# Projecting three pairs of sequences in one go, and filter tiles over all partitions, in a state-space stage

## The chip, the cores and the metric

The kernel runs on one core of a Trainium2 chip, as one launch. The metric is the device time of that launch in microseconds (us). The kernel before took 2997.39 us, the median of three runs (2995.61 to 3007.63).

## The reference, cut to what matters

The model has four levels of residual layers over an input of 8 sequences, 256 positions and 128 features, all float32. Two layers are touched by the change. The first is the state-space layer of level 2. Its recurrence is linear and does not depend on the input, so the kernel computes it as a causal filter of 256 taps for each of 256 channels:

```python
x_proj = x @ w_in + b_in
gate = jax.nn.sigmoid(x @ w_gate + b_gate)

def step(h, xt):
    h = jnp.einsum('cnm,bcm->bcn', A, h) + B_ssm[None] * xt[:, :, None]
    y = jnp.einsum('bcn,cn->bc', h, C_ssm)
    return (h, y)
...
y = ssm_out * gate
return y @ w_out + b_out
```

The second is the gate of the delta-rule layer of level 1, of which one line is moved to another form:

```python
h1 = jax.nn.gelu(gate_in @ mlp1_w.T + mlp1_b)
logits = h1 @ mlp2_w.T + mlp2_b
```

`h1` has 128 features for each of 4 heads and each position, `logits` has 4.

## The kernel before, in words

The 8 sequences are four pairs of 512 positions (4 tiles of 128). Two streams share the core: stream A computes pairs 0 and 2, stream B pairs 1 and 3. A has PSUM banks 0 to 3, B banks 4 to 7, and each has its own region of SBUF. Each layer is a set of programs, one for an engine, which yield a wait before they go on. A planner (class `Weave`, L216) runs all programs against a table of costs and writes out one fixed order of instructions for each engine: of the programs that are ready it takes the one whose wait ends first, with a tie going to stream A. In the eighth to tenth layer it adds a small penalty to the stream that is ahead (`lead`). A planned order is kept on the chip, so an instruction that is late holds up what stands behind it on its engine, of either stream. Work on the state-space filter (`prepare`) has the lowest rank and fills gaps of VectorE and GpSimd.

**The gate of the delta rule** (`gate_sources`). The four products with `mlp1` (`up`) go through a Gelu on ScalarE into `hidden`, named `square` in the trace since it uses that buffer. Then 16 matmuls (`down`) each load a 128x128 tile of `hidden` as weights and stream the 4 columns of `mlp2` past it. VectorE adds the bias and goes on with the softmax. This runs four times, once for each pair.

**The state-space layer** has two parts. `project_channels` runs once for each pair: it normalizes x (VectorE statistics, two small ScalarE functions, a scaling on VectorE), transposes it on TensorE, forms the time-reversed copy (`flip`) as four matmuls, copies both from PSUM (`stream_a` or `stream_b`, and `back`), forms the gate from two 512-column matmuls and a Sigmoid, and forms u from 64 matmuls with 128x32 weights, which VectorE adds to a bias. The results of all pairs lie at the end of A's region, so no pair may write them before A has finished its last layer of phase one (`channels_free`). A runs it for pair 0, then 2, and B for pair 1, then 3.

`state_space` then works through 16 groups of 16 channels. For each, VectorE and ScalarE spread u over block-diagonal tiles, TensorE multiplies them with the filter windows of the group (64 float32 matmuls with 32-column weights, in four column groups of the array), ScalarE copies the result out of PSUM (`y`), and a DMA turns it into `yT`. The windows are Toeplitz rows: partition r holds the filter shifted by r samples, so a window is read from DRAM as overlapping rows of 1 KB. They lie in a ring of 9 slots. The loads of the first nine groups are issued long before the stage; the other seven follow as slots come free. All loads and all 16 moves `yT<-y` are issued by SyncE, the move of a group behind the load of the group nine further on. After group 8 to 15 the first half of channels is gated and projected to the output (`project(k, 0)`, between groups 12 to 15), and the second half at the end.

The blocks of `spread` have to be zero between the written parts; GpSimd clears them when stream B has finished phase one.

Of the kernel before, what the change touches and what calls it, by code (L numbers as in the profile page):

```python
# [9 lines left out]
ALU = mybir.AluOpType  # L10
# [3 lines left out]
P = 128  # L14
BATCHES = 8
# [357 lines left out]
def tile(a, t):  # L373
    return a[:, t * P:(t + 1) * P]
# [918 lines left out]
def delta_rule(m, st, x):  # L1293
# [17 lines left out]
              "down logit low exps floored product_s mix_s osq orms oroot normed_o oturned ocopied out_o summed")  # L1311
# [342 lines left out]
def gate_sources(m, st, x, L, o, a, H, D):  # L1654
# [15 lines left out]
    def vector(ve):  # L1670
# [21 lines left out]
        yield ve.wait_ge(s.down, 1)  # L1692
        ve.tensor_tensor(b.logit[:, :, :], st.ps(0)[:, 0:G * S].rearrange("p (g s) -> p g s", s=S),
# [43 lines left out]
    def scalar(act):  # L1737
# [23 lines left out]
    def tensor(pe):  # L1761
# [22 lines left out]
        mm.then_inc(s.down)  # L1784
# [21 lines left out]
BLOCKS = T // ROWS  # L1806

# [101 lines left out]
def project_channels(m, st, x, k):  # L1909
# [4 lines left out]
    L = Layer(m, NORM + "flipped kept_back u gate")  # L1914
    s = L.s
    a = Arena(m, st.first, st.size)
    n_ = normalize(m, st, L, a, x, st.tok[:, :, :], st.xT[:, :])
    b = a.many(back=[P, TOK])
    o = m.channels
    by_block = lambda bank: st.ps(bank).rearrange("p (j c) -> p j c", j=BLOCKS)  # L1920
    bias = w.s_bin.unsqueeze(1).to_broadcast([P, BLOCKS, CH // FOLD])

    def tensor(pe):
        yield from n_.tensor(pe)
        yield pe.wait_ge(m.load["l2a"], 16)
        for t in range(NT):
            mm = pe.matmul(st.tiles(1)[:, t, :], st.tok[:, t, :], w.flip, start=True, stop=True)
        mm.then_inc(s.flipped)
        yield pe.wait_ge(s.xT, 1)
        for c in range(2):  # L1930
            pe.matmul(st.ps(2 + c), tile(w.s_gate, c), st.xT[:, :], start=True, stop=True).then_inc(s.gate)
        yield pe.wait_ge(s.kept_back, 1)
        for q in range(SEQS):
            for j in range(BLOCKS):
                at = (TPS * q + j // FOLD) * P + (FOLD - 1 - j % FOLD) * ROWS
                for g in range(FOLD):
                    mm = pe.matmul(by_block(q)[ROWS * g:ROWS * g + ROWS, j, :], b.back[:, at:at + ROWS],
                                   w.s_in[:, CH // FOLD * g:CH // FOLD * (g + 1)], start=True, stop=True,
                                   tile_position=(0, ROWS * g), skip_group_check=True)
            mm.then_inc(s.u)  # L1940

    def scalar(act):
        yield from n_.scalar(act)
        yield act.wait_ge(s.flipped, 1)
        act.activation(b.back[:, :], st.ps(1), ACT.Copy).then_inc(s.kept_back)
        yield act.wait_ge(*m.channels_free)
        for c in range(2):
            yield act.wait_ge(s.gate, c + 1)
            act.activation(o.gate[:, c, k, :], st.ps(2 + c), ACT.Sigmoid, bias=w.s_bgate[:, c:c + 1]).then_inc(m.gates)

    def vector(ve):
        yield from n_.vector(ve)
        yield ve.wait_ge(*m.channels_free)
        for q in range(SEQS):
            yield ve.wait_ge(s.u, q + 1)
            ve.tensor_tensor(o.u[:, :, :, SEQS * k + q].rearrange("p c j -> p j c"), by_block(q), bias, ALU.add
                             ).then_inc(m.us)
# [4 lines left out]
def state_space(m, st, every):  # L1962
# [4 lines left out]
    L = Layer(m, "zeroed spread_v spread_a used kept moved_0 moved_1 gated out half biased")  # L1967
    s = L.s
    o = m.channels
    a = Arena(m, m.ring_after, m.ring_after_size)  # L1970
    KEPT, AHEAD = 11, 4
    GROUPS = CH // (FOLD * WINDOWS)
    HALF = GROUPS // 2
    b = a.many(y=[P, KEPT, T], yT=[P, 2, PASSES, TOK], spread=[P, AHEAD, WINDOWS, BLOCKS, FOLD, BATCHES])
# [4 lines left out]
    def load(sp, i):  # L1979
        for g in range(FOLD):  # L1980
            sp.dma_start(m.ring[mine(g), i % SLOTS, :, :], windows(m, g, FOLD * WINDOWS * i, WINDOWS)
                         ).then_inc(m.slots[i % SLOTS], 16)

    def sync(sp):
# [5 lines left out]
        for i in range(GROUPS):  # L1990
            if i + SLOTS < GROUPS:
                yield sp.wait_ge(s.used, i + 1)
                load(sp, i + SLOTS)
            yield sp.wait_ge(s.kept, i + 1)
            rows = b.yT[FOLD * WINDOWS * (i % HALF):FOLD * WINDOWS * (i % HALF + 1), i // HALF, :, :]
            sp.dma_start(rows.rearrange("p k (q t) -> p (k q) t", q=SEQS), b.y[:, i % KEPT, :]
                         ).then_inc(moved[i // HALF], 16)

    def pool(po):
        yield po.wait_ge(*m.after_free)  # L2000
        for i in range(AHEAD):
            po.memset(b.spread[:, i, :, :, :, :], 0.0).then_inc(s.zeroed)

    def spread(e, i, groups, signal):

        yield e.wait_ge(s.zeroed, min(i, AHEAD - 1) + 1)
        if i >= AHEAD:
            yield e.wait_ge(s.used, i - AHEAD + 1)
        for g in groups:
            out_ = b.spread[mine(g), i % AHEAD, :, :, g, :]  # L2010
            u = o.u[mine(g), WINDOWS * i:WINDOWS * i + WINDOWS, :, :]
# [11 lines left out]
    def tensor(pe):  # L2023
        yield pe.wait_ge(m.us, BATCHES)
        yield pe.wait_ge(m.gates, BATCHES)
        for i in range(GROUPS):
            yield pe.wait_ge(m.slots[i % SLOTS], 16 * FOLD * (i // SLOTS + 1))
# [21 lines left out]
    def scalar(act):  # L2049
        yield act.wait_ge(m.us, BATCHES)  # L2050
        for i in range(GROUPS + 1):
            if i < GROUPS:
                yield from spread(act, i, (0, 1), s.spread_a)
            if i:
                yield act.wait_ge(s.used, i)
                if i > KEPT:
                    yield act.wait_ge(s.moved_0, 16 * HALF)
                act.activation(b.y[:, (i - 1) % KEPT, :], out(i - 1), ACT.Copy).then_inc(s.kept)

    def vector(ve):  # L2060
        yield ve.wait_ge(m.load["rows"], 16)
        yield ve.wait_ge(m.us, BATCHES)
# [3 lines left out]
        yield ve.wait_ge(m.gates, BATCHES)  # L2066
# [26 lines left out]
    return L.run(SP=sync, PE=tensor, ACT=scalar, DVE=vector, POOL=pool)  # L2093
# [536 lines left out]
def build(m):  # L2630
# [35 lines left out]
    m.us, m.gates = Signal("us"), Signal("gates")  # L2666
# [4 lines left out]
    for st, pair in ((A, keep.stream_a), (B, keep.stream_b)):  # L2671
        st.two, st.xT = pair, pair[:, 1, :]
        st.tok = pair[:, 0, :].rearrange("p (t n) -> p t n", t=NT)
# [14 lines left out]
    m.channels = ch.many(u=[P, CH // FOLD, BLOCKS, BATCHES], gate=[P, 2, PASSES, TOK])  # L2688
    m.ring_after, m.ring_after_size = first_b, size
    m.after_free = (B.x_done, 2 * len(PHASE_ONE))  # L2690
# [224 lines left out]
```

## Time and profile before

| | us |
|---|---|
| median of three runs | 2997.39 |
| lowest, highest | 2995.61, 3007.63 |
| the profiled execution, its own time | 3004.72 |
| its span in the trace | 3003.4 |
| TensorE busy | 2496.0 (83%) |
| VectorE busy | 2083.9 (69%) |
| ScalarE busy | 1427.4 (48%) |
| GpSimd busy | 562.9 (19%) |

The profile is of one execution. Its page gives busy times, a strip of 40 slices, DMA queues and groups of instructions. The trace behind it can be asked for the instructions of a stretch in order of time, for busy times by stretch, for who waited for whom, for DMA traffic, and for the chain of work that ended last. All positions below are us from the start of the span. The state-space layer lies from about 2033 to 2134.

### The profile page before, as it was taken

What the parts mean: (1) busy time and instruction counts of PE and PEld (TensorE: products, weight loads), DVE (VectorE), ACT (ScalarE), POOL (GpSimd) and SP (SyncE); (2) the same over time, 40 slices, a digit from 0 to 9 for tenths busy, and PEclk for the clock granted to TensorE, in tenths of its full rate; (3) what the DMA queues carried; (4) which work ended last, traced back from release to release, by engine and by line L of the source; (5) the groups of instructions that cost most, each with busy time, mean ns of one, the idle gap of its engine ahead of it and who ended that gap; (6) DMA issues with size and microseconds to landing.
All of it is one profiled execution on the core that took longest, in us unless ns stands there. A gap on an engine that the chain in (4) does not pass through costs nothing. (4 is left out here: it accounts for less than half of the span.)

```text
span 3003.4 us, 42278 instructions
## 1 busy us (share of the span) xinstructions
PE 2496.0 (83%) x16294; PEld 1600.6 (53%) x16294; DVE 2083.9 (69%) x4044; ACT 1427.4 (48%) x2601; POOL 562.9 (19%) x486
## 2 busy tenths in 40 slices
PE   5789897886898677897978869977778989779889
PEld 1257674553585422575745547846555554555554
DVE  6988887998898899998879976564572142652331
ACT  5533335885552365233358866435334434335342
POOL 2710001125791027100012205500010100000100
PEclk8999998997887589998989989958789999899999
DMA  3000001110000000000021130003100000000000
GB/s 154 0 1 1 1 1 28 40 43 8 1 1 1 1 0 1 1 20 16 1 81 43 43 72 1 1 1 59 22 1 1 1 2 1 8 1 1 1 1 7
DMA packets 29657, 49.96 MB, mean 17 GB/s; under 512 B 6032, under 2 KB 19088, under 8 KB 28944
## 3 DMA queue, kind: packets, MB, share of 16 engines
q1 hardware_dynamic: 29456, 47.26, 6.0%
q8 instruction: 129, 2.11, 0.3%
q14 instruction: 72, 0.59, 0.1%
HBM read 26.92 MB, written 1.44 MB: 9 GB/s over the span
## 5 line engine op out<-in xcount | busy, mean ns | idle before, releaser
L146 PEld LDWEIGHTS ps<-held_ffn,hidden 128*128 128x128 f32 x2304 | 301.0, 192 | 141.8 <-issue 123.1
L164 ACT ACTIVATE grown<-ps,bias_grown 128x512 f32<-128x512 f32 x288 | 197.8, 687 | 309.1 <-PE ps L146 306.7
L146 PE MATMUL ps<-held_ffn,hidden 128*128 128x128 f32 x2304 | 305.3, 276 | 9.5 <-DVE hidden L183 9.5
L177 POOL TENSOR_TENSOR qk<-conv,held_const 128x512 f32<-128x512 f32 x64 | 89.7, 1402 | 946.2 <-DVE conv L183 946.2
L183 DVE SCALAR_TENSOR_TENSOR conv<-conv_in,held_l1a,conv 128x512 f32<-128x512 f32 x288 | 237.5, 843 | 22.6 <-ACT conv L164 19.4
L177 POOL TENSOR_TENSOR long<-long,product 128x512 f32<-128x512 f32 x136 | 198.3, 1509 | 128.9 <-ACT product L164 127.2
L183 DVE SCALAR_TENSOR_TENSOR hidden<-ps,bias_kept,grown 128x512 f32<-128x512 f32 x288 | 214.9, 748 | 7.1
L180 DVE TENSOR_SCALAR grown<-grown,bias_fallen 128x512 f32<-128x512 f32 x288 | 138.7, 482 | 66.1 <-ACT grown L164 59.6
L177 POOL TENSOR_TENSOR part<-state,c_rows 128x512 f32<-128x512 f32 x128 | 162.3, 1294 | 83.3 <-issue 51.1
L146 PE MATMUL ps<-part,held_const 128*128 128x512 f32 x256 | 146.3, 663 | 9.9 <-POOL part L177 6.4
L146 PE MATMUL ps<-stream_a,held_ffn 128*128 128x512 f32 x288 | 147.9, 598 | 0.8 <-ACT stream_a L164 0.8
L146 PE MATMUL ps<-stream_b,held_ffn 128*128 128x512 f32 x288 | 147.7, 597 | 0.7 <-ACT stream_b L164 0.7
L189 DVE TENSOR_TENSOR_SCAN state<-decay,ps 128x512 f32<-128x512 f32 x128 | 147.0, 1199 | 0.1
L207 POOL MEMSET wide_q<- 128x1536 f32 x8 | 11.0, 1378 | 724.7 <-DVE stream_b L180 674.9
L186 DVE TENSOR_REDUCE wide_q<-ps 128x4 f32<-128x512 f32 (+1 forms) x128 | 113.4, 950 | 48.1 <-PE ps L146 48.1
L164 ACT ACTIVATE probs<-ps 128x768 f32<-128x768 f32 x128 | 96.5, 808 | 88.2 <-PE ps L146 88.0
L146 PE MATMUL ps<-yn,nT 128*128 128x64 f32 (+2 forms) x640 | 115.0, 313 | 10.9 <-DVE yn L177 7.2
L192 DVE COPY outT<-ps 128x256 f32<-128x256 f32 x64 | 27.0, 422 | 135.2 <-PE ps L146 134.8
L146 PE MATMUL ps<-a,held_l3f 128*128 128x512 f32 x256 | 111.7, 593 | 0.5 <-DVE a L183 0.4
L146 PE MATMUL ps<-b,held_l3f 128*128 128x512 f32 x256 | 111.3, 592 | 0.0
L177 DVE TENSOR_TENSOR x<-x,ps 128x512 f32<-128x512 f32 x52 | 35.5, 682 | 109.1 <-PE ps L146 102.3
L146 PEld LDWEIGHTS ps<-yn,nT 128*128 128x128 f32 x640 | 96.6, 201 | 13.6 <-issue 7.7
(443 smaller groups left out, 5543.8 us busy)
## 6 DMA issues: line engine op xcount, KB each, us to landing
turned<-conv SPq DMA_DIRECT2D x256, 64.0 KB, 2.0
ring<-lags SPq DMA_DIRECT2D x64, 128.0 KB, 4.6
held_ffn<-in_ffn SPq DMA_DIRECT2D x1, 4690.0 KB, 17.9
held_l1a<-in_l1a SPq DMA_DIRECT2D x2, 2120.0 KB, 15.6
held_l3f<-in_l3f SPq DMA_DIRECT2D x1, 2824.0 KB, 12.7
yT<-y SPq DMA_DIRECT2D x16, 128.0 KB, 5.1
out<-x SPq DMA_DIRECT2D x4, 256.0 KB, 2.6
held_rows<-in_rows SPq DMA_DIRECT2D x1, 788.5 KB, 7.2
```

What stands on the lines that cost most here:

```text
L146: ins = self.real.matmul(out, lhsT, rhs, **kw)
L164: return self.sent(self.real.activation(out, a, func, **kw), 0.13 + columns(out) / 1150, 0.14)
L177: return self.vector(self.real.tensor_tensor(out, a, b, op), columns(out), out, a, b)
L180: return self.vector(self.real.tensor_scalar(out, a, p, q, *ops), columns(out) // 2 + 40, out, a)
L183: return self.vector(self.real.scalar_tensor_tensor(out, a, p, b, first, second), columns(out) + 60, out, a, b)
L186: return self.sent(self.real.tensor_reduce(out, a, axis, op, **kw), 0.065 + columns(a) / 960, 0.13)
L189: return self.sent(self.real.tensor_tensor_scan(out, a, b, first, one, two), 0.04 + columns(out) / 480, 0.13)
L192: return self.vector(self.real.tensor_copy(out, a), columns(out), out, a)
L207: return self.vector(self.real.memset(out, value), columns(out) // 2, out)
```

## The change

It has three parts.

1. In `gate_sources`, `mlp2` is padded with zeros to 32 columns and becomes the weights: four matmuls of 512 columns, one for each head, each in its own column group of the array and issued as its `hidden` is ready. ScalarE copies the 128x512 result and TensorE transposes it in four tiles; VectorE reads the logits from there.

2. `project_channels` takes a list of pairs. Stream A does pairs 1, 0 and 2 in one call, B only pair 3. All normalizations come first, then all copies, then gates and u for pair after pair. u is stored with the channel innermost, so VectorE writes it without a stride and the spreading reads it with one. The clearing of `spread` is moved from GpSimd to VectorE, behind u of pair 3 in B's program.

3. In `state_space` a load fills one of the four windows of a group over all 128 partitions, where before it filled all four windows of 32 partitions; there are still four loads of 128 rows of 1 KB for each group. The moves `yT<-y` are issued by ScalarE, each after the spreading of four groups ahead, and no longer by SyncE.

```diff
@@ gate_sources, VectorE, ScalarE, TensorE
-        yield ve.wait_ge(s.down, 1)
-        ve.tensor_tensor(b.logit[:, :, :], st.ps(0)[:, 0:G * S].rearrange("p (g s) -> p g s", s=S),
+        yield ve.wait_ge(s.down_turned, 1)
+        ve.tensor_tensor(b.logit[:, :, :], st.ps(0).rearrange("p (g s) -> p g s", s=D)[:, :, 0:S],
+        yield act.wait_ge(s.down, 1)
+        act.activation(hidden[:, 0, :], st.ps(1), ACT.Copy).then_inc(s.down_kept)
-        yield pe.wait_ge(s.hidden, H)
-        for t in range(NT):
-            for h in range(H):
-                at = (t * H + h) * S
-                mm = pe.matmul(st.ps(0)[:, at:at + S], tile(hidden[:, h, :], t), w.mlp2, start=True, stop=True)
+        for h in range(H):
+            yield pe.wait_ge(s.hidden, h + 1)
+            mm = pe.matmul(st.ps(1)[D * h:D * h + D, :], w.mlp2, hidden[:, h, :], start=True, stop=True,
+                           tile_position=(0, D * h), skip_group_check=True)
         mm.then_inc(s.down)
+        yield pe.wait_ge(s.down_kept, 1)
+        for t in range(NT):
+            mm = pe.transpose(st.tiles(0)[:, t, :], tile(hidden[:, 0, :], t), m.ident)
+        mm.then_inc(s.down_turned)
@@ windows
-def windows(m, g, first, n):
-    base = m.lags[first + g:first + g + 1, P - ROWS:P - ROWS + T]
-    return bass.AP(base.tensor, base.offset, [[1, ROWS], [FOLD * LAGS, n], [1, T]])
+def windows(m, first):
+    base = m.lags[first:first + 1, P - ROWS:P - ROWS + T]
+    return bass.AP(base.tensor, base.offset, [[LAGS, FOLD], [1, ROWS], [1, T]])
@@ project_channels
+        for r in range(n):
+            yield from turn(r)
+        for own, n_ in norms:
+            yield pe.wait_ge(own.xT, 1)
+        yield pe.wait_ge(s.kept_back, n)
+        for r in range(n):
+            ...
-            ve.tensor_tensor(o.u[:, :, :, SEQS * k + q].rearrange("p c j -> p j c"), by_block(q), bias, ALU.add
-                             ).then_inc(m.us)
+                ve.tensor_tensor(o.u[:, SEQS * k + q, :, :], by_block(2 + q), bias, ALU.add).then_inc(us)
+        if st.name == m.follower:
+            for i in range(AHEAD):
+                ve.memset(m.ahead.spread[:, i, :, :, :, :], 0.0).then_inc(m.zeroed)
@@ state_space
-        for g in range(FOLD):
-            sp.dma_start(m.ring[mine(g), i % SLOTS, :, :], windows(m, g, FOLD * WINDOWS * i, WINDOWS)
-                         ).then_inc(m.slots[i % SLOTS], 16)
+        for v in range(WINDOWS):
+            sp.dma_start(m.ring[:, i % SLOTS, v, :], windows(m, FOLD * (WINDOWS * i + v))).then_inc(m.slots[i % SLOTS], 16)
-            yield sp.wait_ge(s.kept, i + 1)
-            rows = b.yT[FOLD * WINDOWS * (i % HALF):FOLD * WINDOWS * (i % HALF + 1), i // HALF, :, :]
-            sp.dma_start(rows.rearrange("p k (q t) -> p (k q) t", q=SEQS), b.y[:, i % KEPT, :]
-                         ).then_inc(moved[i // HALF], 16)
-    def pool(po):
-        yield po.wait_ge(*m.after_free)
-        for i in range(AHEAD):
-            po.memset(b.spread[:, i, :, :, :, :], 0.0).then_inc(s.zeroed)
+        for i in range(GROUPS):
+            yield act.wait_ge(s.used, i + 1)
+            if i >= KEPT:
+                yield act.wait_ge(s.moved_0, 16 * HALF)
+            act.activation(b.y[:, i % KEPT, :], out(i), ACT.Copy).then_inc(s.kept)
+            if i + AHEAD < GROUPS:
+                yield from spread(act, i + AHEAD, (0, 1), s.spread_a)
+            rows = b.yT[FOLD * WINDOWS * (i % HALF):FOLD * WINDOWS * (i % HALF + 1), i // HALF, :, :]
+            yield act.wait_ge(s.kept, i + 1)
+            act.dma_start(rows.rearrange("p k (q t) -> p (k q) t", q=SEQS), b.y[:, i % KEPT, :]
+                          ).then_inc(moved[i // HALF], 16)
@@ build
+    m.pairs_of = {"a": 3, "b": 1}
+    m.follower, m.zeroed = "b", Signal("zeroed")
-        layers[st.name] += [project_channels(m, st, x(k), k) for k in pairs]
+    three = [(x(1), 1, (B.x_done, len(PHASE_ONE))), (x(0), 0, None), (x(2), 2, None)]
+    layers["a"].append(project_channels(m, A, three))
+    layers["b"].append(project_channels(m, B, [(x(3), 3, None)]))
```

## Rows read from the trace of the kernel before

**Rows 1.** The page: span, busy time, share and instructions of each engine.
```profile
span 3003.4 us, 42278 instructions
PE 2496.0 (83%) x16294; PEld 1600.6 (53%) x16294; DVE 2083.9 (69%) x4044; ACT 1427.4 (48%) x2601; POOL 562.9 (19%) x486
```

**Rows 2.** Busy time by stretch: engines, TensorE clock, DMA share, GB/s.
```profile
1960.00:2020.00 60.00, 45.06 (x144) 27.92 (x142) 38.99 (x71) 25.20 (x33) 0.00 (x0) 0.57 0.00 1
...
2056.00:2074.00 18.00, 15.88 (x427) 11.40 (x425) 8.05 (x19) 11.38 (x17) 0.00 (x0) 0.96 0.01 3
2074.00:2124.00 50.00, 40.31 (x1056) 33.89 (x1056) 17.00 (x42) 19.45 (x48) 0.00 (x0) 0.93 0.66 117
```

**Rows 3.** The chain of work that ended last, 1960 to 2180: start, us, what.
```profile
2001.99 7.00 PE ps L146 x32
...
2099.80 1.80 SPq L212
2101.60 0.04 issue
2101.65 7.29 DMA yT<-y
2108.96 0.70 DVE yT L177
...
2122.52 2.94 DMA yT<-y
...
2133.14 0.69 DVE x L177
```

**Rows 4.** In order of time, 1978 to 1997: the gate's down product.
```profile
1983.25 1.06 PE L155 MATMUL ps<-held_const,stat 128*64 128x128 f32 x4
...
1984.80 6.99 PE L146 MATMUL ps<-held_l1b,square 128*128 128x4 f32 x32 [0.48 <-ACT square L164]
...
1991.82 0.23 DVE L177 TENSOR_TENSOR logit<-ps,held_rows 128x64 f32<-128x64 f32 x1 [9.28 <-PE ps L146]
```

**Rows 5.** Busy time by stretch, around and after the first pairs' gates.
```profile
1050.00:1340.00 290.00, 238.23 (x923) 127.01 (x923) 278.83 (x479) 133.03 (x215) 85.35 (x74) 0.92 0.00 1
```

**Rows 6.** In order of time, 2018 to 2080: ends of both streams, projection.
```profile
2032.76 0.66 DVE L177 TENSOR_TENSOR x<-x,y 128x512 f32<-128x512 f32 x1
...
2047.67 0.69 DVE L177 TENSOR_TENSOR x<-x,y 128x512 f32<-128x512 f32 x1
...
2054.37 1.24 PE L155 MATMUL ps<-held_const,stream_a 128*128 128x128 f32 x4 [7.53 <-DVE stream_a L180]
...
2057.65 1.06 PE L146 MATMUL ps<-held_const,stream_b 128*128 128x128 f32 x8
...
2058.54 1.88 PE L146 MATMUL ps<-stream_a,held_l2a 128*128 128x512 f32 x4
...
2060.36 1.99 PE L146 MATMUL ps<-held_l2a,back 128*32 128x64 f32 x128
...
2074.11 2.52 DVE L192 COPY spread<-u 32x256 f32<-32x256 f32 x8
```

**Rows 7.** Line 207, the memsets: duration min/median/max in ns.
```profile
L207 POOL MEMSET spread<- x4: 951/1018/1092, 2033.5 to 2036.3; 128x1024 f32 x4
...
L207 DVE MEMSET product<- x1: 272/272/272, 1343.9 to 1343.9; 128x256 f32 x1
```

**Rows 8.** In order of time, 2080 to 2142: groups of the stage.
```profile
2086.70 0.55 SPq L212 DMA_DIRECT2D yT<-y  x1
2087.17 0.39 ACT L164 ACTIVATE y<-ps 128x256 f32<-128x256 f32 x1 [0.70 <-PE ps L146]
...
2087.58 0.86 ACT L164 ACTIVATE spread<-u 32x256 f32<-32x256 f32 x2
2089.13 0.38 ACT L164 ACTIVATE y<-ps 128x256 f32<-128x256 f32 x1 [0.70 <-PE ps L146]
...
2102.72 2.15 PE L146 MATMUL ps<-ring,spread 128*32 128x256 f32 x59 [1.67 <-issue]
...
2121.97 1.16 PE L146 MATMUL ps<-held_l2a,yT 128*128 128x128 f32 x8
```

**Rows 9.** DMA traffic 1755 to 1790, the first 36 loads: packets, MB, share.
```profile
q1 hardware_dynamic: 5184, 4.72, 69.0%
```

**Rows 10.** DMA traffic 1762 to 1784: GB/s in 40 slices.
```profile
GB/s 162 274 192 190 220 261 209 210 216 209 220 199 231 207 216 209 210 222 207 224 194 255 192 218 203 214 214 210 227 203 233 196 233 203 224 121 24 11 0 0
```

**Rows 11.** DMA traffic 0 to 60, loads of weights over 128 partitions: GB/s in 40 slices.
```profile
GB/s 0 176 339 237 324 312 411 424 560 425 400 550 425 425 450 255 430 430 452 334 312 23 0 0 0 0 0 0 5 0 0 0 0 0 0 0 0 0 5 0
```

More of the change, by code:

```diff
@@ L1921, in project_channels @@
     bias = w.s_bin.unsqueeze(1).to_broadcast([P, BLOCKS, CH // FOLD])
+    gates, us = m.gates[st.name], m.us[st.name]
     def tensor(pe):
-        yield from n_.tensor(pe)
-        yield pe.wait_ge(m.load["l2a"], 16)
-        for t in range(NT):
[L1927 to L1931, printed above, removed]
@@ L1942, in scalar, with turn @@
-    def scalar(act):
-        yield from n_.scalar(act)
-        yield act.wait_ge(s.flipped, 1)
-        act.activation(b.back[:, :], st.ps(1), ACT.Copy).then_inc(s.kept_back)
+        def turn(r):
+            if r >= 2:
+                yield pe.wait_ge(norms[r - 2][0].xT, 1)
+                yield pe.wait_ge(s.kept_back, r - 1)
+            yield from norms[r][1].tensor(pe)
+            yield pe.wait_ge(m.load["l2a"], 16)
+            for t in range(NT):
+                mm = pe.matmul(st.tiles(2 * (r % 2) + 1)[:, t, :], toks[r][:, t, :], w.flip, start=True, stop=True)
+            mm.then_inc(s.flipped)
@@ new lines, in scalar, with keep, open_ @@
+    def scalar(act):
+        def keep(r):
+            yield act.wait_ge(norms[r][0].turned, NT)
+            yield act.wait_ge(s.flipped, r + 1)
+            act.activation(xTs[r], st.ps(2 * (r % 2)), ACT.Copy).then_inc(norms[r][0].xT)
+            act.activation(backs[r], st.ps(2 * (r % 2) + 1), ACT.Copy).then_inc(s.kept_back)
+        def open_(r):
+            for c in range(2):
+                yield act.wait_ge(s.gate, 2 * r + c + 1)
+                act.activation(o.gate[:, c, pairs[r][1], :], st.ps(c), ACT.Sigmoid, bias=w.s_bgate[:, c:c + 1]
+                               ).then_inc(gates)
+        for own, n_ in norms:
+            yield from n_.root(act)
+        for r in range(n):
+            yield from keep(r)
@@ L1946, in scalar @@
         yield act.wait_ge(*m.channels_free)
-        for c in range(2):
-            yield act.wait_ge(s.gate, c + 1)
-            act.activation(o.gate[:, c, k, :], st.ps(2 + c), ACT.Sigmoid, bias=w.s_bgate[:, c:c + 1]).then_inc(m.gates)
+        for r in range(n):
+            yield from open_(r)
     def vector(ve):
-        yield from n_.vector(ve)
+        for own, n_ in norms:
+            yield from n_.vector(ve)
         yield ve.wait_ge(*m.channels_free)
-        for q in range(SEQS):
-            yield ve.wait_ge(s.u, q + 1)
-            ve.tensor_tensor(o.u[:, :, :, SEQS * k + q].rearrange("p c j -> p j c"), by_block(q), bias, ALU.add
-                             ).then_inc(m.us)
+        for r, (x, k, when) in enumerate(pairs):
+            for q in range(SEQS):
+                yield ve.wait_ge(s.u, SEQS * r + q + 1)
+                ve.tensor_tensor(o.u[:, SEQS * k + q, :, :], by_block(2 + q), bias, ALU.add).then_inc(us)
@@ L2049, in scalar @@
     def scalar(act):
[L2050 to L2058, printed above, removed]
+        for name, n in m.pairs_of.items():
+            yield act.wait_ge(m.us[name], SEQS * n)
+        for i in range(AHEAD):
+            yield from spread(act, i, (0, 1), s.spread_a)
+        for i in range(GROUPS):
[9 more added lines that the diff above has]
+                          ).then_inc(moved[i // HALF], 16)
     def vector(ve):
         yield ve.wait_ge(m.load["rows"], 16)
-        yield ve.wait_ge(m.us, BATCHES)
+        for name, n in m.pairs_of.items():
+            yield ve.wait_ge(m.us[name], SEQS * n)
         for i in range(AHEAD):
@@ L2671, in build @@
     for st, pair in ((A, keep.stream_a), (B, keep.stream_b)):
+        st.pair = pair
         st.two, st.xT = pair, pair[:, 1, :]
```

85 lines of the change are left out of this document (50 added, 35 removed).

## The prediction, made before the changed kernel was run

> **What bounds the kernel now.** I began with the page: one core, TensorE busy 83% of the span, VectorE 69% [rows 1]. Those shares are means over layers with different limits, so I cut the trace by stretch around what the change touches [rows 2]. From 1960 to 2020, the delta rule's gate for pairs 2 and 3, TensorE is busy 45 of 60 us at a granted clock of 0.57, near its lower level of 1.2 GHz. From 2056 to 2074, the projection, it is busy 15.9 of 18 us at 0.96. From 2074 to 2124, the filter groups, the DMA share reaches 0.66. Next I followed the chain of work that ended last [rows 3]: a down product of 7.00 us at 2001.99; later SyncE's queue, then 7.29 us in which a move `yT<-y` lands, on which the gating at 2108.96 waits. So in the filter stage the end is set by DMA, not TensorE. The instructions show it again: `y` evictions follow at 1.96 us (2087.17, 2089.13) as long as TensorE runs, and group 12 starts at 2102.72 after a wait [rows 8].
>
> **Sum base.** The profiled execution took 3004.72 us against a span of 3003.4, so 1.3 us lie around it; the median is 2997.39, 7.3 lower. I work out a difference and put it on both.
>
> **Down product.** Removed: 16 matmuls (32 records) with a weight load of 128x128 each, 6.99 us from 1984.80, and 7.00 us again at 2001.99 [rows 3, 4]. Added: four 512-column matmuls. Four column groups do run at once: in a filter group 16x8x4 such matmuls would take far longer one by one than the 1.96 us seen between evictions. At the lower clock one 512-column float32 product takes about 1.9 us, twice half of the 1.88 us that two gate products take at the upper clock [rows 6]. The first three run beside the wait for the last Gelu; only the last is on the path. Then a ScalarE copy (0.6) and four transposes (1.06, the same kind as in rows 4), with two handovers of 0.2: 1.9 + 0.6 + 1.1 + 0.4 = 4.0 us, so 3 us less each time. For pairs 2 and 3 both blocks stand in one TensorE order, one after the other, and VectorE waits 9.28 us for the first [rows 4]: 6 us go. For pairs 0 and 1 what follows is bound by VectorE, busy 279 of 290 us from 1050 to 1340 with filter preparation in its gaps [rows 5]; there 6 us of latency bring 0 to 6, I take 3. Sum: -9 (-6 to -12).
>
> **Projection.** At upper clock a pair costs TensorE 0.7 transposes, 1.06 flip, 1.88 gates, 1.99 u: 5.6 us [rows 6]. B ends phase one at 2033.4, A at 2048.4. Before, pair 1 is done under A's last layer, and three pairs follow: first transpose 2054.37, first spreading 2074.11, 25.7 us after A's end [rows 6]. The change works as meant if A ends first: pairs 1, 0, 2 (17 us of TensorE) begin under B's last layer, which needs 5 to 6 us of it, and pair 3 ends last. From 2036.5 on that is 17 + 6 + 5.6 = 28.6 us plus 1 for the last u, so 2066: -8. If B stays first, A's three pairs still follow its end, packed closer with fewer table loads: -2 to +1. The stream order turned once already, and whether the planner's new order turns it back the trace can't say; I take -7 for the one, 0 for the other. Writing u without a stride saves 0.35 us (1.04 to the 0.69 of other 128x512 additions), two of them on the path, in these figures.
>
> **Memsets.** GpSimd's four (1018 ns) lay in idle time, so removing them gives nothing. VectorE's cost 272 ns for 256 columns [rows 7]; for 1024, 0.92 by the slope from smaller ones and 1.09 at four times. They have no wait between them and stand directly behind u of pair 3, ahead of the first spreading: 4 x 1.0 = +4 us, on the path, with no cover in either order. Projection and memsets together: -3, or +4 if B stays first.
>
> **Filter stage: TensorE and ScalarE.** ScalarE's round is 0.39 + 0.86 + 0.55 for the move + waits of 0.08 = 1.9 us, just under 1.96 [rows 8]. Behind the move's wait on `kept` stand the next eviction and spreading; TensorE has four spread tiles and eight banks in hand, so this costs nothing; if an issue took 0.7, it would be 16 x 0.1. SyncE loses its moves, and 7 x 0.6 us of issue with them, but the queue was slow because its transfers were.
>
> **Filter stage: loads.** This is the term that decides. Before, 36 loads ran at 192 to 261 GB/s, mostly 210 [rows 10], each writing 32 partitions; loads over 128 partitions ran at 425 to 450 [rows 11]. Each engine thus needs 77 ns for a 1 KB row in the first and could do it in 38. 5184 packets for 36 loads are 144 each: 128 rows and 16 small ones, one for each engine [rows 9]. All 16 engines share in a load whose outermost counts are 32 and 32. The new source pattern is [4, 32, 256]: its outermost count is 4. If a transfer is divided along that dimension, as 16 small packets on counts of 32 and 128 allow, then only four engines carry a load, with 32 rows each, and a group needs 4 x 32 = 128 rows of each of them: 4.9 us at 38 ns, 9.9 at 77. I take 60 ns, 7.7 us, since four engines share two halves of the partitions less evenly than sixteen do but don't crowd 32 partitions. A move adds 8 rows on each, about 1 us (11 moves and 28 loads filled 31.6 us to 2108.9, of which the loads at 213 GB/s are 17.2, so 1.3 for a move). 8.7 x 7 groups = 61 us. The first of them is issued when group 0 is done, 3.3 us after the end of u, landing takes 2.3 more, the last group 2 to 4 (TensorE idles between groups and its clock falls), and from the end of group 15 to the end of the layer it is 11.9 as now (2121.97 to 2133.83). 3.3 + 61 + 2.3 + 3 + 11.9 = 81.5 us, against 59.8 now (2074.1 to 2133.8): +22. With 38 ns and 0.6 for the move: -1; with 77 and 1.3: +39. The nine preloaded groups grow to some 90 us at most and have 290.
>
> The Trainium skill, "DMA: Bandwidth & Descriptors", section "Why a DMA increments its semaphore by 16 and not by 1", says that the number of engines is the largest one up to 16 that divides the slowest dimension of both patterns; here that is four. The small packets of rows 9 agree with it, and no transfer in this trace has a smaller count. Its page "SBUF — State Buffer", section "Door 1: The DMA port swizzle", says that 32 partitions reach half of the ports, which agrees with 210 against 430 GB/s and speaks for this change: by that alone the loads would only get faster.
>
> **Sum.** -9 - 3 + 22 = +10: 2997.4 + 10 = 3007 us; the profiled execution by the same sum 3015. That lies within 0.5% (15 us), about what a measurement of this kernel can tell from no change.
>
> **Rivals.**
> 1. *All 16 engines still carry a load.* Then loads of 0.5 MB take 1.2 us and a move 1.3, together above 1.96 us but with nine slots in hand; TensorE sets the pace: 1 + 16 x 1.96 + 3 x 1.16 + 11.9 = 47.8, -12. With -9 and -3: 2973. For it: the doubling in rows 11. Against: the outermost count of 4. Chance 0.2.
> 2. *Four engines at today's 77 ns a row.* Engines with rows for partitions 32e to 32e+31 step through the same part of the memory together and crowd as now. The stage takes +39, and the sum is +27: 3024; with B still first, 3031. Decides from about 65 ns a row on. For it: the same rows took 77 ns. Against: four, not 16, writers. Chance 0.25.
> 3. *Four engines at 38 ns*, loads just keep up: 2985. Chance 0.05.
> 4. *The part on the streams does nothing*, since B still ends first: +7 on any of them; half likely, within their ranges.
>
> **How the numbers follow.** Forecast (four engines, 45 to 65 ns) 0.5, its own range 2988 to 3016. Faster by over 0.5% (below 2982.4): rival 1 nearly whole and a little of 3, 0.2. Slower (above 3012.4): rival 2 and the upper end of the forecast, 0.32. Within: 0.48. The range reaches from rival 1 to rival 2 with B first, 2970 to 3032.
>
> **What would show it.** In the changed trace: small packets per load, 4 or 16; the GB/s of the preload (50 to 110, or above 300); TensorE idle in front of groups 10 to 15 with the loads as releaser, evictions 7 to 10 us apart; four memsets of 1 us between the last u and the first spreading; the down block at 4 us; whether `stream_a` or `stream_b` holds the last normalization of phase one. The sum fails most easily by the 60 ns, and by a new order of the streams in layers that the change doesn't touch.

## The result, and the profile after

| | before | after |
|---|---|---|
| median, us | 3004.12 (20 runs) | 2990.58 (20 runs) |
| lowest, highest | 2989.3, 3011.99 | 2975.2, 3007.35 |
| ratio, 95% interval | | 0.996 [0.9945, 0.9974] |
| profiled execution, its own time | 3004.72 | 2975.2 |
| its span | 3003.4 | 2973.9 |

The kernel after is 12 us faster (0.004 x 3004), not 10 us slower; the forecast was a difference, put on the 2997.39 us of three runs. The profiled execution of after is the fastest of its 20, so the two profiles differ by 29.5 us; 10.9 of them lie behind the stage (870.3 us before, 859.4 after), where the change has no instruction. Single spans are therefore no measure of this change; stretches of one profile are, where they repeat in others.

The page of after:

```profile
span 2973.9 us, 42131 instructions
PE 2455.8 (83%) x16214; PEld 1563.1 (53%) x16214; DVE 2084.7 (70%) x4048; ACT 1434.7 (48%) x2603; POOL 560.2 (19%) x482
```

TensorE is busy 40 us less than in [rows 1] and its weight loads 38, VectorE and GpSimd as before, ScalarE 7 us more. Busy times by stretch of after (second gate, projection, groups, rest of the stage; the columns are those of [rows 2], each engine with its count, then TensorE's granted clock, DMA share and GB/s):

```profile
1957.32:1977.15 19.83, 14.91 (x48) 5.04 (x48) 9.03 (x15) 14.92 (x19) 0.00 (x0) 1.00 0.00 1
...
2022.00:2041.50 19.50, 17.29 (x546) 11.76 (x545) 10.58 (x18) 10.73 (x18) 0.00 (x0) 1.00 0.01 3
2041.50:2092.00 50.50, 36.66 (x912) 30.07 (x912) 18.99 (x35) 25.05 (x44) 0.00 (x0) 0.80 0.36 95
2092.00:2114.50 22.50, 14.95 (x180) 12.56 (x179) 6.61 (x10) 0.77 (x2) 0.00 (x0) 0.77 0.17 50
```

In the groups the DMA share is 0.36 where [rows 2] has 0.66, and TensorE is idle 14 of 50 us. The chain that ended last, in the stage of after (start, us, what):

```profile
2020.58 1.09 PE ps L155 x4
...
2023.01 16.33 PE ps L146 x536
2039.36 0.70 DVE u L177
...
2041.52 2.21 PE ps L146 x61
...
2051.20 18.43 DMA ring<-lags
...
2069.68 4.12 PE ps L146 x64
...
2086.34 10.13 DMA ring<-lags
...
2096.51 8.18 PE ps L146 x136
...
2105.12 3.00 DMA yT<-y
...
2114.53 0.69 DVE x L177
```

In [rows 3] the move `yT<-y` stood on the chain with 7.29 us; now two waits for loads hold it for 28.6 us. The same in order of time on TensorE:

```profile
2041.52 19.86 PE L146 MATMUL ps<-ring,spread 128*32 128x256 f32 x640 [2.23 <-DVE spread L192]
2069.68 4.07 PE L146 MATMUL ps<-ring,spread 128*32 128x256 f32 x64 [8.30 <-DMA ring<-lags]
2075.10 3.80 PE L146 MATMUL ps<-ring,spread 128*32 128x256 f32 x64 [1.35 <-DMA ring<-lags]
2083.03 4.07 PE L146 MATMUL ps<-ring,spread 128*32 128x256 f32 x64 [4.13 <-DMA ring<-lags]
...
2096.51 4.07 PE L146 MATMUL ps<-ring,spread 128*32 128x256 f32 x64 [4.24 <-DMA ring<-lags]
```

Ten groups run without a pause; each of the four below waits for its load and takes 4 us in place of 2. Traffic of the preload in after, 1755 to 1790, GB/s in 40 slices; and from 1738 to 1850, all 36 loads (queue, packets, MB, share):

```profile
GB/s 96 96 96 98 94 98 96 96 96 96 97 96 97 95 97 96 96 97 95 98 96 96 96 96 97 96 97 95 97 96 96 97 95 98 96 96 96 96 115 97
```
```profile
q1 hardware_dynamic: 4752, 4.72, 12.1%
```

This is the disputed step of the forecast, and it came as said: 4752 packets for 36 loads are 132 each, 128 rows and 4 small ones, where [rows 9] gave 144. The DMA share from 1755 to 1790 is 0.27, near four of 16 engines. With four engines, 96 GB/s are 24 each, or 42 ns for a row of 1 KB. So the loads did become the bound. The stage, from its first filter matmul to the start of the last addition to x, took 58.0 us before (2075.1 to 2133.14) and 73.0 after (2041.5 to 2114.53). The kernel got faster despite it, so 27 us came from elsewhere.

### The profile page after: what moved, and what is told of

Read it like the earlier page. It is cut to its first block and busy times, and to the rows that moved or that the text cites. A ratio compares the mean times of both kernels' runs of the same rounds, so it can differ in the third digit from the quotient of the medians.

```text
span 2973.9 us, 42131 instructions
## 1 busy us (share of the span) xinstructions
PE 2455.8 (83%) x16214; PEld 1563.1 (53%) x16214; DVE 2084.7 (70%) x4048; ACT 1434.7 (48%) x2603; POOL 560.2 (19%) x482
```

## Experiments

Baselines ran beside each; all ratios are to the kernel before, and us are the ratio times 3000.

| kernel | ratio, interval | us | stretch | stage |
|---|---|---|---|---|
| before | | | 26.7, B first | 58.0 |
| after | 0.996 [0.9945, 0.9974] | -12 | 24.9, A first | 73.0 |
| e1 gate alone | 0.9933 [0.9907, 0.9959] | -20 | 27.6, A first | 56.5 |
| e2 after, old loads | 0.9935 [0.9907, 0.9963] | -20 | 24.9, A first | 58.3 |
| e3 loads alone | 1.009 [1.0062, 1.0118] | +27 | 27.4, B first | 82.6 |
| e4 projection alone | 1.0002 [0.9985, 1.0019] | +1 | 31.6, B first | 54.9 |
| e5 loads by 16 engines | 0.9891 [0.9853, 0.9928] | -33 | 24.9, A first | 53.0 |
| e6 32 columns | 1.0033 [1.0011, 1.0056] | +10 | 27.1, B first | 55.0 |
| e7 e2, memsets on GpSimd | 0.9952 [0.9929, 0.9975] | -14 | 26.5, A first | 59.7 |
| e8 e7, moves on SyncE | 0.9937 [0.9915, 0.996] | -19 | 26.7, A first | 54.4 |
| e9 after, old gate | 1.0067 [1.0047, 1.0086] | +20 | 31.6, B first | 75.6 |
| e10 e1, other order of loads | 0.9931 [0.9899, 0.9964] | -21 | 28.4, A first | 55.3 |

"Stretch" is from the end of the last addition to x of phase one to the first filter matmul, with the stream that ended first; both columns are from one profile of each kernel. The kernel before, e1 and e6 have the same instructions in the stage, and it took 58.0, 56.5 and 55.0 us: a difference of 3 us in that column says nothing.

### e1: the gate alone

The kernel before with only the edits to `gate_sources` and the padded `mlp2`.

```diff
...
-                mm = pe.matmul(st.ps(0)[:, at:at + S], tile(hidden[:, h, :], t), w.mlp2, start=True, stop=True)
...
+            mm = pe.matmul(st.ps(1)[D * h:D * h + D, :], w.mlp2, hidden[:, h, :], start=True, stop=True,
+                           tile_position=(0, D * h), skip_group_check=True)
...
```

> The kernel before with only the gate's down product in its new form (four 512-column matmuls in four column groups, a copy, four transposes). Theory G, the gates bring nearly the whole gain: 15 to 25 us less than the kernel before, both gate stretches (about 950 to 1050 and 1960 to 2030) 8 to 13 us shorter each, with a higher granted clock in the second. Rival P, the gates bring only what I predicted for their path, 9 us (6 to 12), and the rest of what the trace after shows is the order of the streams: then 6 to 12 us less here, and the gate stretches 3 us shorter per gate.

2979.92 us, -20: more than twice the forecast -9, by the smallest of the three parts, and within the 15 to 25 of theory G. The gate stretches, each from its first `statT` to its last logits, shrank by more than the 8 to 13 us expected: from 62.2 to 47.4 in the first, from 33.65 to 19.83 in the second. Stream A also ends phase one first here, with the old projection. The first pairs' gate, TensorE of e1 in order of time:

```profile
981.38 1.07 PE L146 MATMUL ps<-square,held_l1b 128*32 128x512 f32 x3
...
982.23 1.92 PE L146 MATMUL ps<-square,held_l1b 128*32 128x512 f32 x5
984.07 4.08 PE L146 MATMUL ps<-adj,mixT 128*128 128x32 f32 x32
```

and the same work in the kernel before:

```profile
979.73 6.99 PE L146 MATMUL ps<-held_l1b,square 128*128 128x4 f32 x32
986.57 7.01 PE L146 MATMUL ps<-adj,mixT 128*128 128x32 f32 x32
```

The down product holds TensorE for 3 us, not 7, and what follows it, the other stream's recurrence (`adj,mixT`), runs in 4.08 us, not 7.01, at a granted clock of 0.91, not 0.50. Counted from the first `statT` (970.06 in e1, 967.42 before), that stream's next step (`src`) came 7 us sooner, after 19.1 us in place of 26.2, while the logits of this gate came no sooner, after 19.7 us in place of 19.3. The saving here is not latency of one gate but room on the engine in front of the other stream.

### e2: the kernel after with the old loads

```diff
-        for v in range(WINDOWS):
-            sp.dma_start(m.ring[:, i % SLOTS, v, :], windows(m, FOLD * (WINDOWS * i + v))).then_inc(m.slots[i % SLOTS], 16)
+        for g in range(FOLD):
+            sp.dma_start(m.ring[mine(g), i % SLOTS, :, :], windows(m, g, FOLD * WINDOWS * i, WINDOWS)
+                         ).then_inc(m.slots[i % SLOTS], 16)
```

> The changed kernel with the window loads in their old form (32 partitions, four windows each, outermost counts 32 and 32). Theory L, four engines carry each new load and this costs the filter stage about 15 us net of what the moves on ScalarE's queue give: the stage from the first group to the end of the layer falls from 73.7 us to 50 to 60, evictions stay near 2 us apart, and the kernel is 14 to 25 us faster than the changed one. Rival S, the stage is longer since the moves and loads now start on two queues that collide: then it stays above 68 us and the time within 5 us of the changed kernel.

-20 us, 7.5 below after (0.9935 against 0.996, whose intervals overlap), and the stage 14.7 shorter. The stage is what theory L expected; the time is not, which was to fall by 14 to 25. No wait for `ring` is left, yet TensorE does not run through. In order of time:

```profile
2050.70 11.26 PE L146 MATMUL ps<-ring,spread 128*32 128x256 f32 x345 [2.23 <-DVE spread L192]
2062.28 4.13 PE L146 MATMUL ps<-ring,spread 128*32 128x160 f32 x127 [0.32 <-issue]
2070.65 5.68 PE L146 MATMUL ps<-ring,spread 128*32 128x160 f32 x126 [4.24 <-issue]
2079.47 8.91 PE L146 MATMUL ps<-ring,spread 128*32 128x192 f32 x234 [3.14 <-issue]
```

and the DMA queues of e2 from 2058 to 2090:

```profile
q1 hardware_dynamic: 3228, 2.93, 55.2%
q10 hardware_dynamic: 1595, 1.45, 25.2%
q8 instruction: 6, 0.10, 1.5%
```

TensorE stops inside a group, for nothing that the program waits for, and between two stops it runs 126 or 127 matmuls, while loads (q1) and moves (q10) fill the engines and six packets of 16 KB fetch instructions (q8). Before had such stops too, of 0.5 to 1.7 us; in after, where the DMA share is 0.36, there is none in the first ten groups. That late instructions cause them fits both; no run took the fetches away, so it is argued and not shown. Moves on their own queue thus brought the stage nothing here.

### e3: the new loads alone

The edit of e2 the other way, on the kernel before.

> The kernel before with only the loads in the new form (one window over 128 partitions, source outermost count 4). Theory L: small packets fall from 16 to 4 per load, the preload runs at 96 GB/s, and the stage grows by 15 to 30 us, so does the time (more than the 15 us net of the changed kernel, since the moves stand behind the loads on SyncE's queue here). Rival S: no more than 5 us slower.

3030.44 us, +27, and the stage 24.6 longer: the loads cost what the stage shows. It is more than the 15 of after, as the moves stand behind the loads on SyncE's queue, and TensorE waits for what they bring:

```profile
2121.89 2.04 PE L146 MATMUL ps<-held_l2a,yT 128*128 128x128 f32 x8 [21.70 <-DVE yT L177]
```

This part is a loss by itself.

### e4: the projection alone

The kernel before with `project_channels` for three pairs, the layout of u, the memsets on VectorE and the spreading four groups ahead; the gate, the loads and SyncE's moves are the old ones.

> The kernel before with only the projection in the new form: three pairs by stream A, u with the channel innermost, memsets on VectorE; old gate, old loads, moves on SyncE. Predicted -7 with A ending phase one first, 0 with B first, and +4 for the memsets: -3 or +4. Theory G expects here no more than 5 us either way. Rival P (the streams' order makes the gain) expects 10 us less or more.

1.0002 [0.9985, 1.0019]: nothing. B still ends first, and the stretch grows by 4.9 us. On its chain stand the memsets, four of them 1.07 apart:

```profile
2048.07 0.91 DVE spread L207
...
2051.30 0.91 DVE spread L207
2052.21 0.24 DVE moments L204 x4
```

The stage is 3.1 shorter, no more than kernels with the same stage differ by (e6: 3.0), so a gain from the earlier spreading isn't shown. The +4 us expected for this order lie within the interval of the time.

### e5: loads over 128 partitions, by 16 engines

```diff
-    base = m.lags[first:first + 1, P - ROWS:P - ROWS + T]
-    return bass.AP(base.tensor, base.offset, [[LAGS, FOLD], [1, ROWS], [1, T]])
+    base = m.lags[first:first + 1, 0:T]
+    return bass.AP(base.tensor, base.offset, [[1, P], [1, T]])
```

On the kernel after; 128 shifts of one channel stand where 32 shifts of each of four belong.

> The changed kernel with each window load reading 128 shifted rows of one channel, source counts 128 and 256, so it leaves out the windows of the other three channels and only its time counts. It writes the same 128 partitions of 1 KB. Theory L says that the outermost count alone sets the engines: 16 small packets per load, a preload at 350 to 430 GB/s, and a filter stage of 50 to 56 us where the changed kernel has 73. The rival is that loads over 128 partitions are slow for their many partitions: then the preload stays near 97 GB/s and the stage near 73 us.

-33 us, the stage 53.0, where after has 73.0: with the same bytes, rows, partitions and issues, only the pattern of the source and the addresses it reads differ. Its preload, 1738 to 1800, packets and GB/s:

```profile
DMA packets 5135, 4.70 MB, mean 76 GB/s; under 512 B 576, under 2 KB 5132, under 8 KB 5132
GB/s 217 227 243 260 276 279 249 270 295 283 290 121 0 0 0 0 0 0 11 0 0 0 0 0 0 0 0 0 0 0 0 0 0 0 11 0 0 0 0 0
```

576 small packets for 36 loads are 16 each, so all 16 engines carry it. Its rate, 267 GB/s on average over the ten slices after the first, stays below the 350 to 430 expected and the 425 of [rows 11]. The stage is 20.0 us shorter than after, the time 21 (0.9891 to 0.996, with an interval of 22 us from end to end on e5, of four runs). So the split over engines is what the new loads cost, and their 128 partitions are not. That the other addresses had a part in it is not excluded, though four small packets a load against 16 need no such part.

### e6: wider down products

```diff
-                at = (t * H + h) * S
-                mm = pe.matmul(st.ps(0)[:, at:at + S], tile(hidden[:, h, :], t), w.mlp2, start=True, stop=True)
+                at = (t * H + h) * D
+                mm = pe.matmul(st.ps(0)[:, at:at + D], tile(hidden[:, h, :], t), w.mlp2, start=True, stop=True)
```

On the kernel before, to see whether it is the narrow stream of 4 columns that lets the clock fall.

> The kernel before with the 16 down matmuls kept, but with mlp2 padded to 32 columns, so each streams 32 columns for its weight load, not 4. Theory C, the narrow matmuls let TensorE's clock fall and this made half of the gates' gain: the granted clock stays near 1.0 over the second gate stretch where it was 0.50, the down block takes 3.5 us instead of 7, and the kernel is 8 to 15 us faster than before. Rival, the gain of the new form lies in its own path and the order that follows: the clock falls as before and the time is within 3 us.

+10 us, and the block in e6:

```profile
1985.67 6.96 PE L146 MATMUL ps<-held_l1b,square 128*128 128x32 f32 x32 [1.31 <-ACT square L164]
```

The stretch ahead of the block and the block itself, in e6 (columns as above; the second figure is that of the weight loads):

```profile
1976.45:1985.67 9.22, 5.52 (x15) 2.00 (x15) 5.99 (x4) 9.13 (x11) 0.00 (x0) 1.00 0.00 0
1985.67:1992.55 6.88, 6.88 (x32) 6.82 (x32) 0.00 (x0) 0.42 (x1) 0.00 (x0) 0.51 0.00 0
```

6.96 us with 32 columns, 6.99 with 4 [rows 4]: the time lies in the 128x128 weight loads, busy 6.82 of the 6.88 us. The granted clock is 1.00 ahead of the block and 0.51 in it, so it falls with wide columns too, and the theory of the narrow stream falls with it. The time missed both expectations: of the +10, 6.8 us lie behind the stage in this profile (877.1 us against 870.3 before), where the edit has no instruction; the rest was not followed.

### e7 and e8: memsets, then moves, put back

e7 is e2 with the memsets on GpSimd; e8 is e7 with the moves on SyncE (the spreading stays ahead).

```diff
+    def pool(po):
+        yield po.wait_ge(*m.after_free)
+        for i in range(AHEAD):
+            po.memset(b.spread[:, i, :, :, :, :], 0.0).then_inc(m.zeroed)
```
```diff
+            yield sp.wait_ge(s.kept, i + 1)
+            rows = b.yT[FOLD * WINDOWS * (i % HALF):FOLD * WINDOWS * (i % HALF + 1), i // HALF, :, :]
+            sp.dma_start(rows.rearrange("p k (q t) -> p (k q) t", q=SEQS), b.y[:, i % KEPT, :]
...
-            act.dma_start(rows.rearrange("p k (q t) -> p (k q) t", q=SEQS), b.y[:, i % KEPT, :]
```

> The changed kernel with the loads in their old form and the clearing of the spread tiles back on GpSimd. The four memsets stand between the last u and the first spreading on VectorE (0.91 us each, 1.07 apart, in the projection-only run). Predicted: 4 us less than the same kernel with the memsets on VectorE, from 24.9 to 21 us between the end of phase one and the first group. The rival: they hide behind ScalarE's own spreading or the last x update, and it is within 1 us.

> The run before with the moves yT<-y back on SyncE's queue, each behind a load, while the spreading four groups ahead stays. If moves on their own queue only take engine time from the loads and from TensorE's instruction fetches (blocks of 127 matmuls with gaps of 3 to 4 us ahead of them in the run with old loads), the stage falls from 58.3 to 55, as in the projection-only run, and this kernel is the fastest so far, 25 to 32 us below the kernel before. If the separate queue helps, the stage grows by 2 us or more.

-14 and -19 with overlapping intervals, both no better than e2, so both forecasts of time missed. In e7 the stretch is 26.5, not 21: with A first the memsets cost nothing on VectorE, as the rival had it. In e8 the stage is 54.4, as expected if the moves' own queue only takes from the loads, and 5.3 below e7; the time is 5 below, which the intervals don't tell from nothing. So with 16 engines on the loads, ScalarE's queue brought the moves no gain, and a loss of up to some 5 us is left open. In both profiles the clock of the second gate was the lower one, and that gives the price of it (busy times by stretch, from the first `statT` to the last logits, e7):

```profile
1966.90:1992.46 25.56, 21.27 (x48) 6.75 (x48) 7.74 (x15) 14.93 (x19) 0.00 (x0) 0.69 0.00 1
```

### e9: the kernel after with the old gate

> The kernel after with the down product of the gate as it was before: new projection, memsets on VectorE, new loads and moves stay. Theory 1 (the gate is worth about 20 us and turns the order of the streams, the parts act independently): without it stream B ends phase one first, as in the kernel before, the first filter group starts 31 us after the last x of phase one (26.7 before, the memsets on the path), the stage takes 70 to 83 us as in the kernels with the new loads (73.0 after, 82.6 with the new loads alone), and the time is 1.004 to 1.009 of the kernel before (+12 to +27 us). Theory 2 (the new projection brings its gain by itself, whatever the gate does): stream A ends first here too, the stretch is 25 us as in the kernel after, the memsets and the loads take back what it brings, and the time is within 0.3% of the kernel before.

1.0067, +20 us: the first theory, in each of its figures. B ends first again, the stretch is 31.6 with the memsets in it, and the stage is 75.6. TensorE in order of time:

```profile
2105.21 3.93 PE L146 MATMUL ps<-ring,spread 128*32 128x256 f32 x64 [7.41 <-DMA ring<-lags]
2110.94 2.17 PE L146 MATMUL ps<-ring,spread 128*32 128x256 f32 x64 [1.80 <-DMA ring<-lags]
2118.46 4.07 PE L146 MATMUL ps<-ring,spread 128*32 128x256 f32 x64 [5.35 <-DMA ring<-lags]
```

Within this change the gate is worth 32 us (+20 to -12), by itself 20. The gate is the only part that turned the order of the streams: in all seven kernels that have it A is first, in all that lack it B. That turn takes the memsets off the path (31.6 to 24.9).

### e10: loads in another order

On e1, where successive loads of 32 partitions now lie in different halves:

```diff
-        for g in range(FOLD):
+        for g in (0, 2, 1, 3):
```

> The kernel before with the new down product, and the four loads of a group issued in the order of partitions 0 to 31, 64 to 95, 32 to 63, 96 to 127, where before it was ascending. Theory 1 (a load of 32 partitions is held to 210 GB/s by the part of the memory it writes, 16 engines crowding on it, and engines that have finished one load go on with the next): if the second load of each pair lies in another part of the memory, some engines write elsewhere while others finish, and the preload of the first 36 loads runs above 230 GB/s; the stage gets shorter by up to 3 us. Theory 2 (all 16 engines step through the loads together, or what holds them is on the reading side): the preload stays at 205 to 215 GB/s on average, and the time stays at that of the kernel with the new down product alone (0.9933 of the kernel before, within 0.003).

The preload of e10 and that of e1, both 1755 to 1780, in GB/s:

```profile
GB/s 334 248 200 293 266 228 180 280 287 293 257 256 225 270 287 248 254 270 262 261 251 257 256 193 15 0 0 0 0 0 0 0 0 0 0 0 0 0 0 0
```
```profile
GB/s 223 229 228 241 231 231 239 220 243 220 241 216 246 226 231 234 229 238 221 248 213 241 226 200 23 0 0 0 0 0 0 0 0 0 0 0 0 0 0 26
```

About 255 against 230. From the first row to the last the 36 loads ran at 251 GB/s here and at 205 to 231 in the seven kernels that issue the same loads in the old order, so 10% over e1 lies outside what those differ by, and part of the limit is where the rows are written. This is one profile. The time is that of e1 (0.9931 to 0.9933), where no wait of TensorE in the stage is for a load.

## Why the prediction was wrong

The forecast was a sum of -9, -3 and +22. What the terms measured:

**Loads and filter stage (+22): right in mechanism, too large.** After shows +15.0 in the stage. Its sum went by 60 ns a row; the preload shows 42. So four engines come near the 38 ns of the lower bound. Sixteen don't: 71 ns a row onto 32 partitions at a time (e1), and 61 onto all 128 (e5, 16 x 1024 bytes / 267 GB/s). No run had four engines write 32 partitions, so how much of that is crowding of partitions and how much the number of writers is open. In the stage, 60.9 us went from the first issue (2043.75) to the end of group 15 (2104.64), where I had 61 + 2.3 + 3 = 66.3; groups 10 to 15 start 6.6 us apart (2069.68 to 2102.47), where I had 8.7: 4 x 32 rows at 42 ns are 5.4, and 1.2 is left for a move. Rival 1 (16 engines, the stage 12 shorter than before) is what e5 measured, but there the stage is only 5.0 shorter, and the stops of e2 are in it (0.53, 2.87 and 1.88 us). The rule of the Trainium skill, "DMA: Bandwidth & Descriptors", section "Why a DMA increments its semaphore by 16 and not by 1", gives four engines; the trace agrees, with 4 small packets a load and 96 GB/s in place of 210. By the Trainium skill, "SBUF — State Buffer", section "Door 1: The DMA port swizzle", partitions 0 to 63 and 64 to 127 have ports of their own. In e10 the loads alternate between them, which brought 10%, and a load of e5 writes all 128 partitions, at 267 GB/s, so half of the ports alone does not explain 210 against 430.

**Down product (-9): the step that failed.** For pairs 2 and 3 I had 3 us for each of two blocks, -6. From the first `statT` to the last logits it was 33.65 us before, and 33.65 to 33.74 in all five profiles with the old form; in e7, e8 and e10, at a granted clock of 0.69 to 0.73, it is 25.1 to 25.6, so -8: near what I worked out. But in the four others with the new form (after, e1, e2, e5) it is 19.82, with the clock granted in full: -13.8. The kernel before (all engines, the columns as above):

```profile
1975.58:2009.22 33.64, 31.40 (x88) 19.21 (x88) 13.55 (x26) 17.25 (x22) 0.00 (x0) 0.55 0.00 0
```

After has 1.00 for the same work, in the first of its rows by stretch above. TensorE was busy 31.4 us there before and 14.9 in after. What my sum left out is that the clock of all that stands beside the block can change with it. In the four other profiles with the old form the clock was granted at 0.95 to 1.00 from the first `statT` to the down block and at 0.50 or 0.51 in it, and it stayed down behind it. Why it stays up with the new form in four profiles isn't shown: wider columns alone didn't keep it up (e6), and in three of seven kernels with the new form it fell behind the new product too. Each is one execution, so how often the other executions of a kernel had the one or the other isn't known.

For pairs 0 and 1 I took -3 of 0 to -6, because VectorE was busy 279 of 290 us [rows 5]. The start of the second gate lies at 1972.5 on average in the five profiles with the old form (1961.7 to 1976.5) and at 1964.9 in the seven with the new (1954.0 to 1971.6): -8 with a wide spread. Counted from the first `statT` of the first gate, the second begins after 1006.4 to 1012.7 us with the old form and after 996.0 to 1001.9 with the new, -10.5 on average. VectorE's work there has the lowest rank where it is filter preparation, and can lie elsewhere; a busy share doesn't make it the bound. What counted was TensorE, held for 7 us in front of the other stream's recurrence (e1). With -8 to -10.5 there and -8 to -14 here, the gate is -16 to -24, and e1 measured -20. The end of phase one says the same: 2045.1 on average in the five profiles with the old form (2035.0 to 2051.2), 2026.2 in the seven with the new (2013.2 to 2036.0). One figure in the working of this term was wrong as well: a filter group has 8 blocks x 4 windows, 32 products in 64 records, and not 16x8x4. That the four column groups run at once follows all the same: 4608 columns one by one would take 8.5 us by the 1.88 us of two 512-column products, and 1.96 was seen.

**Order of the streams.** I said that the trace couldn't tell whether the new order would turn. It turned, and through a part that I had not considered for it: the gate.

**Projection (-7 if A first): wrong.** The stretch fell by 1.8, from 26.7 to 24.9 (27.6 with the old projection and A first, e1: 2.7). The length of the work itself was right: from the end of the first stream to the first spreading I had 32.7 us (2033.4 to 2066.1), and after has 32.5 (2007.6 to 2040.1). What failed is the overlap. My sum kept the 14.9 us between the ends of the two streams before (2033.4 and 2048.4), but with the new gate form they end 8.0 to 9.0 us apart in all seven kernels (13.9 to 16.2 with the old form), in after at 2007.6 and 2016.6, so 6 us less of the work lie under the last layer of B. The gate and u products of all pairs begin only behind it. Busy times by stretch, from A's end:

```profile
2007.60:2016.60 9.00, 6.72 (x29) 5.87 (x30) 5.96 (x25) 6.39 (x10) 0.00 (x0) 0.64 0.00 0
2016.60:2023.00 6.40, 4.99 (x33) 3.82 (x33) 5.36 (x28) 3.17 (x9) 0.00 (x0) 0.97 0.02 4
2023.00:2041.50 18.50, 16.29 (x537) 10.76 (x536) 10.26 (x16) 9.89 (x16) 0.00 (x0) 1.00 0.01 4
```

536 matmuls, 16.3 us, begin only at 2023. By the diff, `pe.wait_ge(s.kept_back, n)` stands ahead of A's first gate, so pair 1, whose x was ready, waits for pair 2's copy. The trace shows a second such wait ahead of it: ScalarE takes the roots (`rstd`) of all of A's pairs before its first copy, and so pair 1, flipped by 2017.2, is copied only after 2020.37:

```profile
2015.29 1.89 PE L146 MATMUL ps<-held_const,stream_a 128*128 128x128 f32 x8
2020.37 0.20 ACT L164 ACTIVATE rstd<-shifted 128x4 f32<-128x4 f32 x1
2020.48 0.58 ACT L164 ACTIVATE stream_a<-ps 128x512 f32<-128x512 f32 x1
```

No run took these waits away. TensorE was idle for 2.3 and 1.4 us in the first two stretches, so filling them could have given back at most 3.7 us, by estimate.

**Memsets (+4 with no cover in either order): half wrong.** They cost 1.07 each, as said, and are on the chain with B first (e4, e9). With A first they run at 2028.70 to 2032.8, when VectorE waits for u of other pairs, and e7 shows no gain from removing them.

**Moves (0): right.** An issue took 0.55 to 0.66 us, but for one of 1.41, and the evictions followed TensorE. Putting the moves back with the old loads (e8 against e7) brought 5 us in the median, within the intervals, so a small cost is not ruled out.

So the sum reads: gate -20, projection and memsets -2, loads +15, which is -7 beside -12 measured; the parts alone (-20, +1, +27) would give +8. They don't add, for two reasons the stretches show: with the gate A is first, the projection loses its memsets' 4.3 from the path and the stretch 6.7 in all (e4 31.6, after 24.9), and the loads cost 15 in the stage with the moves off SyncE (after against e2) and 25 with them behind the loads (e3). That makes +8 - 6.7 - 10 = -9. What is left to -12 is within what the intervals allow, as are the 5 us of the first sum.

e1, e2 and e10, all at 0.993 to 0.994, are faster than the kernel before; against after, at 0.996, their intervals overlap. The simplest of them is the gate alone.

## What to carry to other kernels

Before a DMA is recast, look at the outermost count of both patterns: four in place of 32 put the loads on four engines and cost 8 to 27 us, whichever partitions they reach. When short matmuls are removed, count the engine's time in front of the other stream and what clock the neighbours get, not only the latency of the step. When a sum hides work under the last layer of another stream, ask whether the change moves the end of that stream: here the cover shrank from 15 to 9 us. And read a diff for where a wait collects every pair, since no pair's work can start ahead of it; what that cost here was not measured.

## What was not expected of the hardware

A row of 1 KB took an engine 42 ns when four engines shared a load, and 71 ns (16 x 1024 bytes / 230 GB/s) when sixteen did, in e1; the order of the loads took a tenth off that (e10).

A down product of 16 matmuls takes 7.0 us at 4 and at 32 columns, at a granted clock of 0.50 and 0.51, with the weight loads busy for nearly all of it (e6).

TensorE stopped for 0.3 to 4.2 us in the middle of a group, with 126 or 127 matmuls between two stops, when DMA was full (e2), and in e4 too, by 0.34 to 1.5 us. An engine can stop in such a stage though it waits for none of the data.
